# Denominators of a linear attention: two query blocks back to back instead of one behind each projection

**Trace summary.** The page is one execution under the profiler, slowest core; times in us unless marked ns, Lnnn a source line. Parts: engine busy times, 40 slices in busy tenths (PEclk is TensorE's granted clock), DMA queues, the critical chain, the costliest instruction groups (busy, mean ns, idle before and its releaser), DMA issues.

```text
span 381.7 us, 5298 instructions; the slowest of 8 cores (374.3 to 381.7 us)
## 1 busy us (share of the span) xinstructions
PE 306.7 (80%) x1920; PEld 241.0 (63%) x1920; DVE 194.9 (51%) x657; ACT 158.6 (42%) x256; POOL 88.0 (23%) x89
## 2 busy tenths in 40 slices
PE   0799999985596997876777976976893898979992
PEld 0399855685374875765756765855782675758781
DVE  1710102679796378667624661853671003673864
ACT  2264244400275575423034542332442356655760
POOL 1349100412316007314240000000028000150231
PEclk9999999999699899686558996997998699998997
DMA  6699300000000000041233033013503000000000
GB/s 187 176 257 268 69 1 3 0 2 2 0 0 1 2 0 0 0 83 30 58 83 58 1 69 68 2 34 60 152 5 112 0 2 0 2 0 2 1 27 28
DMA packets 42050, 17.56 MB, mean 46 GB/s; under 512 B 30804, under 2 KB 38952, under 8 KB 42024
## 3 DMA queue, kind: packets, MB, share of 16 engines
q1 hardware_dynamic: 37704, 10.22, 12.4%
q0 software_dynamic: 4032, 6.36, 6.5%
q10 hardware_dynamic: 288, 0.65, 0.5%
HBM read 11.95 MB, written 0.55 MB: 33 GB/s over the span
## 4 chain that ended last, share of the span: by engine, by line
PE 52%; DVE 16%; SPq 9%; issue 7%; POOL 6%; DMA 5%; ACT 4%; POOLq 0%; ACTq 0%; DVEq 0%
SPq L986 7%; PE ps L1082 6%; PE ps L91 5%; PE ps L92 4%; PE ps L93 4%; PE ps L433 4%; PE ps L1089 4%; PE ps L1107 3%; DVE z L350 3%; POOL hid_lo L789 3%; POOL rstd L276 2%; DMA qcat<-negrow 2%; PE ps L1059 2%; DVE stats L257 2%; PE ps L694 2%
## 5 line engine op out<-in xcount | busy, mean ns | idle before, releaser
L1166 ACT ACTIVATE prob<-ps 128x512 f32<-128x512 f32 (+2 forms) x64 | 35.7, 558 | 63.1 <-PE ps L1089 62.3
L1216 DVE CUSTOM_DVE_ANT_0 ps<-ps,bias_q 128x224 f32<-128x224 f32 (+6 forms) x128 | 44.3, 395 | 28.3 <-PE ps L1059 27.6
L693 PE MATMUL ps<-hid_hi,h 128*128 128x512 f32 x128 | 53.9, 421 | 1.4 <-POOL hid_lo L789 1.4
L694 PE MATMUL ps<-hid_lo,h 128*128 128x512 f32 x128 | 52.6, 411 | 0.0
L276 POOL TENSOR_TENSOR rstd<-rstd,minus_half 128x4 f32<-128x4 f32 x18 | 18.7, 1036 | 121.6 <-DVE rstd L263 121.6
L1089 PEld LDWEIGHTS ps<-qcat,k_apart 128*128 128x128 f32 x152 | 28.7, 208 | 23.8 <-issue 18.2
L1089 PE MATMUL ps<-qcat,k_apart 128*128 128x256 f32 (+3 forms) x152 | 29.0, 288 | 16.4 <-DMA qcat<-negrow 16.4
L1059 PE MATMUL ps<-kcat,q_apart 128*128 128x224 f32 (+6 forms) x128 | 29.1, 323 | 5.9 <-DMA q_apart<-qcat 3.9
L381 PE MATMUL ps<-ident,xn 128*128 128x128 f32 x32 | 8.8, 379 | 29.0 <-DVE xn L282 24.5
L755 ACT ACTIVATE hid_hi<-ps,ff_scale 128x512 fp32r<-128x512 f32 x32 | 22.2, 695 | 22.4 <-PE ps L694 22.4
L693 PEld LDWEIGHTS ps<-hid_hi,h 128*128 128x128 f32 x128 | 25.3, 198 | 9.8 <-POOL hid_lo L789 3.1
(11 more groups left out here) (158 smaller groups left out, 674.1 us busy)
## 6 DMA issues: line engine op xcount, KB each, us to landing
h<-in_L_h1t POOLq DMA_DIRECT2D x2, 1024.0 KB, 9.7
h<-in_L_h2t POOLq DMA_DIRECT2D x2, 1024.0 KB, 12.5
q_apart<-qcat SPq DMA_DIRECT2D x32, 64.0 KB, 2.3
k_apart<-kcat SPq DMA_DIRECT2D x16, 88.0 KB, 2.2
bias_k_lo_raw<-bias_by_distance SPq DMA_DIRECT2D x2, 512.0 KB, 16.8
k_apart<-kcat SPq DMA_DIRECT2D x16, 64.0 KB, 2.1
qcat<-negrow SPq DMA_DIRECT2D x64, 2.0 KB, 1.7
wk_raw<-in_L_WK ACTq DMA_DIRECT2D x1, 512.0 KB, 4.3
```

Of the source, the lines that this page charges most:

```text
L693: pe.matmul(ps[:, bank, :], w[:, k, o * P:(o + 1) * P], hid_hi[i][src][:, k, :], start=(k == 0), stop=False)
L694: return pe.matmul(ps[:, bank, :], w[:, k, o * P:(o + 1) * P], hid_lo[i][src][:, k, :], start=False, stop=(k == NB - 1))
L1166: nc.scalar.activation(prob[:, k % 8, cols], ps[:, ring_bank(step), cols], ACT.Exp).then_inc(prob_ready, 1)
L1216: nc.vector.tensor_tensor_reduce(out=o, in0=o, in1=backwards(bias_q[:, g, 0:cols]), scale=1.0, scalar=-FAR, op0=ALU.add, op1=ALU.max, accu ...
```

**Old kernel.**

- time, median of 3 runs: 384.43 us (383.6 to 385.1)
- profiled execution: time: 383.51 us
- profiled execution: span of the slowest core: 381.7 us
- spans of the eight cores: 374.3 to 381.7 us
- mean granted TensorE clock of the cores: 0.897 to 0.918
- TensorE matmul busy: 306.7 us (80%)
- VectorE busy: 194.9 us (51%)
- ScalarE busy: 158.6 us (42%)
- GpSimd busy: 88.0 us (23%)
- chain that ended last, by engine: PE 52%, DVE 16%, SP queue 9%, issue 7%, POOL 6%, DMA 5%, ACT 4%

**Computes.**

```python
Q = sigmoid((inputs @ W_Q).reshape(B, N, H, DK))
K = sigmoid((inputs @ W_K).reshape(B, N, H, DK))
V = (inputs @ W_V).reshape(B, N, H, DV)
KV = einsum('bnhk,bnhv->bhkv', K, V)
num = einsum('bnhk,bhkv->bnhv', Q, KV)
k_sum = K.sum(axis=1)
den = einsum('bnhk,bhk->bnh', Q, k_sum)[..., None] + 1e-08
out = (num / den).reshape(B, N, H * DV) @ W_fc
```

**Patch.** Behind each odd projection n from 3 on, the denominators of blocks n - 3 and n - 2 now stand together; behind even projections there are none. In the closing part of the order the denominators of blocks 12 and 13 stand together behind projection 15, and those of 14 and 15 between spreads 4 and 5. The steps themselves, their operands, the order of projections and spreads in the ring, and the other engines' parts are the same.

```diff
             for n in range(N_Q - 2):
                 order.append(("project", n))
-                if n >= LAG:
-                    order.append(("denominator", n - LAG))
+                if n > LAG and n % 2:
+                    order += [("denominator", n - LAG - 1), ("denominator", n - LAG)]
                 order += extra.get(n, [])
-            order += [("spread", 0), ("project", N_Q - 2), ("denominator", N_Q - 4), ("spread", 1), ("project", N_Q - 1),
-                      ("denominator", N_Q - 3), ("spread", 2), ("spread", 3), ("denominator", N_Q - 2), ("spread", 4),
-                      ("spread", 5), ("denominator", N_Q - 1), ("spread", 6), ("spread", 7)]
+            order += [("spread", 0), ("project", N_Q - 2), ("spread", 1), ("project", N_Q - 1), ("denominator", N_Q - 4),
+                      ("denominator", N_Q - 3), ("spread", 2), ("spread", 3), ("spread", 4), ("denominator", N_Q - 2),
+                      ("denominator", N_Q - 1), ("spread", 5), ("spread", 6), ("spread", 7)]
             outs = [("out", n) for n in range(N_Q)]
```

**Forecast.** The prediction took TensorE's order to bound the stretch from first query projection to last spread; five pairs at 0.20 us (1.0) plus 0.3 for blocks 2, 3 gave 1.3 us off 384.43, so 383.1 us, range 381.5 to 384.9.

**After the run.** The edit saved 0.66% of the run time.

The changed kernel takes 381.79 us (median of 8 runs, 380.81 to 383.17), against 384.5 us for the kernel before in the same comparison. The ratio is 0.9934, with a 95% interval of 0.9907 to 0.9962: about 2.5 us or 0.66% faster by the ratio (1.5 to 3.6 us by the interval); the two medians differ by 2.7 us.

What follows compares the result with a forecast made beforehand.

Steps and rivals of the forecast that it cites:

- What bounds the stretch: First query projection to last spread: waits lie almost wholly on TensorE, ScalarE and VectorE wait, so savings move what follows.
- The price of a round trip: First projection pass behind a denominator block takes 0.43 us against 0.24, so about 0.20 us is lost per return.
- The four pairs in the loop: Denominator pairs ahead of the closing part, among five pairs saving one return each on the path: 5 x 0.20 = 1.0 us.
- a possibility with a gain near 2 us: If a second block is also cheaper than 0.36 us, needing no switch into its mode, the gain is nearer 2 us.
- The pair beside the fold: Blocks 8 and 9: saves nothing, since the fold stands there and its successor pays as before.
- The pair beside the wait for the copies on ScalarE: Blocks 2 and 3: block 2 runs while key-sum transposes wait; ScalarE's copies hold most back, so 0.3 us.
- The closing part: Blocks 12 to 15: pair 12, 13 saves 0.20 us; pair 14, 15 nothing, VectorE multiplying six blocks gapless, 3.67 us.
- The clock as the way to lose: Shifted work meets ten more passes at the lower clock, giving back 2.0 us, ending about 385.1 us; slower 0.09.

**Why the prediction was right, and where it was too small.**

The main cause: a denominator block uses the array as 32-column tiles, the projections use it whole, and a round trip between the two costs about 0.33 us of TensorE, which bounds the stretch up to the closing part. The change makes half as many round trips. Two projections with two blocks took 2.50 us before and 2.17 us after, and the stretch from the first product of the weights to the feed-forward fell from 55.7 to 53.5 us on all eight cores. Of these 2.17 us, 1.67 come from the twelve blocks ahead of the closing part, and 0.50 from the closing part, where the last projection got a better place. The kernel went from 384.5 to 381.79 us, ratio 0.9934 (0.9907 to 0.9962).

The prediction had the mechanism, a loss at each return from a block, but about half of its size: 1.3 us was forecast. The measured time lies near the lower end of its range of 381.5 to 384.9 us, and the outcome that it held likeliest, a change within 0.5% (0.64), did not come.

- *What bounds the stretch was right* ahead of the closing part. TensorE's order carried the chain, and savings on it moved what followed. The norms, transposes and the start of the feed-forward came 2.17 us earlier, and the end of the kernel by about as much: 2.5 us, with an interval of 1.5 to 3.6.
- *The price of a round trip was mis-sized, and this made the forecast too small.* The prediction counted only the way back, 0.20 us, seen as a first pass of 0.43 us where 0.23 is usual. The way in hides inside the block: a single block takes 0.36 us, two take 0.57 and four 1.01, so a block costs 0.21 us and the way in 0.15. The four pairs in the loop that were put at 0.20 us each gave 0.31 to 0.34, together 0.49 us more than forecast. The prediction named this as a possibility with a gain near 2 us; that is what happened in the loop. A block of known work had to be compared with a second one behind it, and the old trace had no two in a row.
- *The pair beside the fold* (blocks 8 and 9) was put at nothing, since the pass behind it pays either way. It gave 0.17 us: one way in was saved.
- *The pair beside the wait for the copies on ScalarE* (blocks 2 and 3) was put at 0.3 us and gave 0.21. ScalarE's two sigmoids and two copies in a row hold it, as said.
- *The closing part* was put at 0.2 us, for one pair of two, since VectorE's six products in a row were to hide the other. It gave 0.50 us, and by another path. Between the first spread and the last projection one tiled block and its return went away, so this projection came 0.56 us earlier. With it came the last sigmoid and a cast on ScalarE, and a subtraction of 4.70 us on GpSimd. A step of VectorE's inversion ends 0.07 to 0.09 us after that subtraction on all eight cores, before and after: it took 0.70 us before, 0.49 after, and 0.29 us where GpSimd was idle. So the subtraction and not the six products ends this part. In the kernel with single blocks one projection later the six products took 0.19 us longer, and the spread behind the inversion came no later. The gain here is one of place, which the prediction did not see, and that its number was only 0.3 us off is luck.
- *The clock as the way to lose* does not show in the time: 2.0 us were to be given back behind the stretch, and the kernel ended about 2.5 us earlier. A smaller loss stays open, since one execution of each kernel cannot tell: the part behind the stretch took 277.9 us before and 280.0 after on average over the cores, and 278.2 to 279.3 in three kernels that are the same there. Within the stretch the clock was the same before and after.

The strongest rival was that the blocks' later places help and not their being together. With single blocks one projection later the stretch took 55.45 us, 0.26 us less than before, so in the loop a later place is worth that much, beside the wait for ScalarE. In the closing part the rival holds for most or all of the 0.50 us, by the path told there; no run moved that one block alone. With blocks in fours in the loop the stretch fell further, to 52.9 us, and with each of 14 blocks cut in two, one half a pass earlier, it rose to 63.1 us and the kernel to 391.81 us.

What makes the trip cost was settled by one more kernel: single blocks in the order before, still float32 between passes of the split operands' type, but with all 128 columns of the array. There a block took 0.89 us, as much as an output block of the same shape in the kernel before (3.57 us for four), and the first pass behind it 0.23 us instead of 0.43. It is not the longer block that hides the return, since behind four tiled blocks of 1.01 us together the pass still took 0.43 us. The change of type costs nothing that shows; the change of tile shape does. Of such a change the Trainium skill says on the page "TensorEngine Tiling (Array Packing)", under Key Properties: "Changing tiling mode (not just tile) drains the TensorE". The traces here agree that the change costs time, and give the size; a drain as such no trace shows. The weight load stands idle about 0.35 us on the way in and 0.20 us on the way back, where it follows without a gap with whole tiles.

**What to carry to other kernels.**

When small column-tiled matmuls stand between whole ones on a full TensorE, count the round trips and put the tiled ones together, as far as what waits for them allows; here each trip saved was worth 0.33 us, and in fours the next limit was a sigmoid and a copy on ScalarE. Price a step by a second one of its kind behind it, or by the period from start to start, and not by the first pass that looks long: half of the cost may lie inside the step. Where several engines share the end of a stretch, look for the instruction whose end moves with it: here it was held by a subtraction on GpSimd that the prediction had not counted. For a change under 1% a stretch between two fixed instructions, read on every core, shows to 0.1 us what the time of the whole kernel shows to 1 us.

**What the hardware showed beyond that.**

Two 32-column tiles take almost as long as four: 0.34 us against 0.36 us, the way in included. Cutting 14 blocks in half therefore cost 7.4 us and not the 4.5 us worked out from the round trips alone.

A multiplication of 128x128 elements on VectorE (`rden_top`) took 0.29 us with GpSimd idle, and 0.48 to 0.73 us when it began during GpSimd's subtraction of 4.70 us. In five kernels, on all eight cores, it then ended 0.07 to 0.10 us after the subtraction; in the kernel with 128-column blocks, where it began after the subtraction had ended, it took 0.29 us again. What holds it was not tested.

The cores of one execution spread by several microseconds, and most of the spread comes from behind the stretch: after the first pass of the feed-forward the same program took 276.6 us on one core and 283.0 on another, while the stretch itself differed by 0.07 us. The mean granted clocks ran from 0.887 to 0.922 over the eight cores; the quickest core had the highest, but the slowest, with 0.906, did not have the lowest.
